# Folding the identity into the first set's subject weights, and making its adapter ranks 512 tokens at a time

**Profiler page.** How to read it: one execution, slowest core, us unless ns; L and a number is a source line. 1 busy time by engine, 2 the same in 40 slices (tenths; PEclk the granted TensorE clock), 3 DMA queues, 4 the chain that set the end, 5 groups by cost and what they waited for, 6 DMA issues and landing times.

```text
span 115.8 us, 2000 instructions
## 1 busy us (share of the span) xinstructions
PE 111.9 (97%) x601; PEld 99.2 (86%) x601; DVE 63.4 (55%) x147; ACT 49.8 (43%) x106; POOL 24.0 (21%) x77
## 2 busy tenths in 40 slices
PE   6999999999999999999999999999999999999990
PEld 6999888888888889999989888888888889999980
DVE  3657964867687776468594534433242243425531
ACT  4076666635768553236434163422432242333220
POOL 4788000062000040432631107000000000020240
PEclk9999999999999999999999999999999999999997
DMA  3999996894223443002316334100000000001102
GB/s 77 332 287 268 260 241 97 209 304 155 56 60 68 112 123 90 0 0 67 74 33 172 68 89 125 58 0 0 0 6 0 0 0 0 0 0 45 48 6 91
DMA packets 17932, 10.48 MB, mean 91 GB/s; under 512 B 9986, under 2 KB 17282, under 8 KB 17922
## 3 DMA queue, kind: packets, MB, share of 16 engines
q1 hardware_dynamic: 17634, 10.10, 33.9%
q10 hardware_dynamic: 288, 0.26, 0.8%
HBM read 8.26 MB, written 2.10 MB: 89 GB/s over the span
## 4 chain that ended last, share of the span: by engine, by line
PE 58%; issue 33%; POOL 3%; DVE 2%; POOLq 1%; ACT 1%; DVEq 0%
PE y_ps L690 4%; PE y_ps L692 4%; PE y_ps L691 4%; PE gate_ps L636 4%; PE gate_ps L638 4%; PE up_ps L638 4%; PE gate_ps L642 4%; PE up_ps L636 4%; PE up_ps L642 4%; PE gate_ps L546 3%; POOL out_sb L392 3%; PE gate_ps L577 2%; PE up_ps L653 1%; PE up_ps L651 1%; PE gate_ps L653 1%
## 5 line engine op out<-in xcount | busy, mean ns | idle before, releaser
L872 DVE TENSOR_TENSOR sg<-up_ps,sg 128x512 f32<-128x512 f32 x16 | 11.1, 692 | 25.6 <-PE up_ps L653 21.7
L470 ACT ACTIVATE hT_hi<-sg 128x512 fp32r<-128x512 f32 x16 | 10.1, 631 | 22.8 <-DVE sg L872 22.8
L690 PE MATMUL y_ps<-wdx,hT_hi 128*128 128x320 f32 (+1 forms) x64 | 19.8, 309 | 0.0
L691 PE MATMUL y_ps<-wdx,hT_hi 128*128 128x320 f32 (+1 forms) x64 | 19.7, 307 | 0.0
L692 PE MATMUL y_ps<-wdx,hT_lo 128*128 128x320 f32 (+1 forms) x64 | 19.7, 308 | 0.0
L382 POOL COPY ad_grp<-ad_raw 128x128 f32 x32 | 9.6, 341 | 44.8 <-DVE wdx L858 32.4
L464 ACT ACTIVATE sg<-gate_ps 128x512 f32<-128x512 f32 x16 | 9.6, 598 | 10.1 <-PE gate_ps L653 7.8
L876 DVE TENSOR_TENSOR hT_lo<-sg,hT_hi 128x512 fp32r<-128x512 f32 x16 | 11.0, 690 | 4.9 <-ACT hT_hi L470 4.9
L392 POOL TENSOR_TENSOR out_sb<-out_sb,x_tok 128x256 f32<-128x256 f32 x7 | 5.2, 739 | 41.0 <-ACT out_sb L482 41.0
L691 PEld LDWEIGHTS y_ps<-wdx,hT_hi 128*128 128x128 f32 x64 | 12.0, 188 | 0.1
L690 PEld LDWEIGHTS y_ps<-wdx,hT_hi 128*128 128x128 f32 x64 | 12.0, 188 | 0.1
(11 more groups left out here) (141 smaller groups left out, 209.9 us busy)
## 6 DMA issues: line engine op xcount, KB each, us to landing
w_raw<-in_Wg SPq DMA_DIRECT2D x4, 256.0 KB, 5.0
w_raw<-in_Wu SPq DMA_DIRECT2D x4, 256.0 KB, 5.5
b_raw<-in_B_all SPq DMA_DIRECT2D x8, 128.0 KB, 5.0
w_raw<-in_Wd SPq DMA_DIRECT2D x2, 512.0 KB, 6.1
bd_raw<-in_B_all SPq DMA_DIRECT2D x32, 32.0 KB, 1.8
out_dram<-x_blk SPq DMA_DIRECT2D x32, 32.0 KB, 1.6
x_tok<-out_dram SPq DMA_DIRECT2D x8, 128.0 KB, 2.3
out_dram<-out_sb SPq DMA_DIRECT2D x8, 128.0 KB, 1.7
```

What stands on the lines that cost most here:

```text
L470: act.activation(hT_hi[:, j % KK], sg[:, j % 2], ACT.Copy).then_inc(hT_hi_ready, 1)
L690: pe.matmul(ps, hT_hi[:, t, group(g)], hi, start=(start and t == ts[0]), stop=False, skip_group_check=True)
L691: pe.matmul(ps, hT_hi[:, t, group(g)], lo, start=False, stop=False, skip_group_check=True)
L872: dve.tensor_tensor(sg[:, j % 2], up_ps[j % 2][:], sg[:, j % 2], ALU.mult).then_inc(h_ready, 1)
```

**Starting point.**

- median of 3 runs: 117.94 us (117.38 to 117.96)
- profiled execution, its time: 117.6 us
- its span: 115.8 us
- TensorE busy: 111.9 us, 97% of the span
- VectorE, ScalarE, GpSimd busy: 63.4, 49.8, 24.0 us
- mean granted TensorE clock: 0.994

**Task.**

```
def reference(x, idx, w, Wg, Wu, Wd, Ag, Bg, Au, Bu, Ad, Bd):  # x: 32 x 32 x 256 f32, idx: 32 values of 0..7
    x = x + einsum('bct,bcd->bdt', x, w[idx])                 # w: 8 x 32 x 32
    def lora(h, W, A, B):                                       # A: 8 x in x 16, B: 8 x 16 x out
        return h @ W + (h @ A[idx]) @ B[idx]
    gate = lora(x, Wg, Ag, Bg)                                  # 256 -> 1024
    up   = lora(x, Wu, Au, Bu)                                  # 256 -> 1024
    return x + lora(silu(gate) * up, Wd, Ad, Bd)                # 1024 -> 256
```

**Patch.** For set 0 the kernel before transposes x into PSUM and adds the product with the plain diagonals to it; set 1 uses diagonals of w0 with ones added on their diagonal, and has no transposes. The change does in set 0 what set 1 does. `w0_one` is now made ahead of all diagonals, half by GpSimd and half by VectorE, and the 32-column identity is built directly by four selects. The ranks of set 0 are made as set 1's: one PSUM bank for gate and one for up, 512 tokens in a product, where they were two halves of 256 tokens that each held both. ScalarE takes all four x1 groups before it rounds A. One warm-up product less.

```diff
-    WARM, WARM_MORE = 8, 1
+    WARM, WARM_MORE = 7, 1
...
             if g < 2:
                 eng.wait_ge(zero_ready, 1)
-                eng.wait_ge(w0_in, 16)
+                eng.wait_ge(w0_one_ready, 2)
             elif g >= GU:
-                eng.wait_ge(w0_one_ready, 1)
                 eng.wait_ge(x1T_done, g - GU + 1)
-            whole = w0_rep if g < GU else w0_one
...
+        def add_ones(eng, half_n):
+            ns = slice(half_n * N // 2, (half_n + 1) * N // 2)
+            eng.wait_ge(ident_c_ready, SG)
+            eng.wait_ge(w0_in, 16)
+            eng.tensor_tensor(w0_one[:, ns], w0_rep[:, ns], ident_c[:].unsqueeze(1).to_broadcast([P, N // 2, C]), ALU.add
+                              ).then_inc(w0_one_ready, 1)
...
-            x1_hi(0)
-            x1_hi(1)
+            for g in range(GU):
+                x1_hi(g)
             a_round(0)
             a_round(1)
-            x1_hi(2)
-            x1_hi(3)
...
+            def rank_in(u):
+                if u == 1:
+                    pe.wait_ge(x1_blk_ready, GU)
+                pe.wait_ge(x1_hi_ready, GU * (u + 1))
                 for m in range(2):
+                    ps = xt_banks[u][m][:]
+                    hi, lo = ([half[:, m, k].rearrange("p r n -> p (r n)") for k in range(K)] for half in (a_hi, a_lo))
                     pe.wait_ge(a_hi_ready, m + 1)
+                    if u == 0 and m == 1:
+                        pe.wait_ge(table_own_ready, 1)
                     for k in range(K):
+                        pe.matmul(ps, hi[k], xs_hi[:, k], start=(k == 0), stop=False)
+                    pe.wait_ge(x1_lo_ready, GU * (u + 1))
                     for k in range(K):
+                        pe.matmul(ps, hi[k], xs_lo[:, k], start=False, stop=False)
                     pe.wait_ge(a_lo_ready, m + 1)
                     for k in range(K):
+                        mm = pe.matmul(ps, lo[k], xs_hi[:, k], start=False, stop=(k == K - 1))
                     mm.then_inc(xt_done, 1)
...
             pe.wait_ge(warm_ready, 1)
             warm(WARM)
-            turn_x(0)
-            l0(0)
+            for g in range(GU):
+                l0(g)
             spread_idx()
-            turn_x(1)
-            l0(1)
-            turn_x(2)
-            l0(2)
-            turn_x(3)
-            l0(3)
             warm(WARM_MORE)
             rank_in(0)
-            rank_in(1)
...
             for g, ns in zip(DVE_DIAG, first):
                 diagonal(dve, g, ns)
-            x1_lo(0)
-            x1_lo(1)
+            for g in range(GU):
+                x1_lo(g)
+            table_mask()
             a_rest(0)
             a_rest(1)
-            x1_lo(2)
-            x1_lo(3)
-            table_mask()
```

More of the change, by code:

```diff
@@ L33, in cond_resid_kernel @@
     TOK = GU * P
-    HT = TOK // 2
-    HS = HT // C
-    H = 2 * U
+    HS = TOK // C
     J = U * KK
-    WARM, WARM_MORE = 8, 1
+    WARM, WARM_MORE = 7, 1
     TAIL = 3
@@ L73, in cond_resid_kernel @@
         act_warm = sb("act_warm", [P, 1])
-        ident = sb("ident", [P, P])
         pe_warm = sb("pe_warm", [P, P])
@@ L88, in cond_resid_kernel @@
         a_lo = sb("a_lo", [P, 2, K, R, N], F32R)
-        xt = sb("xt", [P, 2, 2, HT])
+        xt = sb("xt", [P, 2, TOK])
         xt_hi = sb("xt_hi", [P, 2, TOK], F32R)
@@ L133, in cond_resid_kernel @@
         ident_step = sem("ident_step")
-        ident_ready = sem("ident_ready")
         row_ready = sem("row_ready")
@@ L204, in cond_resid_kernel @@
         wd_raw = w_raw[:, 0:NC // 2].rearrange("p c m k n -> p (c m k n)").rearrange("p (t d) -> p t d", d=D)
-        def half(h):
-            return slice((h % 2) * HT, (h % 2 + 1) * HT)
         def group(g):
@@ L218, in cond_resid_kernel @@
         idx_ps = up_ps[1][:, 0:S]
-        def xt_ps(h):
-            return up_ps[h % 2][:].rearrange("p (m t) -> p m t", m=2)
+        xt_banks = [up_ps, [spare_ps, side_ps]]
         def ad_cols(g):
@@ L348, in diagonal @@
                 last = eng.tensor_copy(w0_diag[at, g % GU, at],
-                                       whole[at, bass.ds(n, 1), :].rearrange("p a c -> p (a c)"))
+                                       w0_one[at, bass.ds(n, 1), :].rearrange("p a c -> p (a c)"))
             last.then_inc(diag_ready[0 if g in DVE_DIAG else 1], 1)
+        def add_ones(eng, half_n):
[4 more added lines that the diff above has]
+                              ).then_inc(w0_one_ready, 1)
         @block.gpsimd
@@ L354, in _ @@
             pool.iota(row[:], pattern=[[0, 1]], base=0, channel_multiplier=1).then_inc(row_ready, 1)
[L355 to L358, removed]
+            pool.memset(ident_c[:], 0.0).then_inc(ident_step, 1)
+            for s in range(SG):
+                pool.wait_ge(ident_step, s + 1)
+                ones = pool.affine_select(out=ident_c[:], in_=ident_c[:], compare_op=ALU.not_equal, fill=1.0,
+                                          base=-s * C, pattern=[[-1, C]], channel_multiplier=1)
+                ones.then_inc(ident_c_ready if s == SG - 1 else ident_step, SG if s == SG - 1 else 1)
             pool.memset(w0_diag[:], 0.0).then_inc(zero_ready, 1)
@@ L361, in _ @@
             first = [adapters(ENG.Pool, g) for g in POOL_DIAG[:2]]
-            pool.wait_ge(ident_ready, 1)
+            add_ones(pool, 1)
             for g, ns in zip(POOL_DIAG[:2], first):
                 diagonal(pool, g, ns)
[L365 to L370, removed]
             for g in POOL_DIAG[2:]:
@@ L417, in a_round, with ranks_hi @@
                                ).then_inc(a_hi_ready, 1)
[L419 to L425, removed]
+            def ranks_hi(u, m):
+                act.wait_ge(xt_ready, 2 * u + m + 1)
+                if u == 1 and m == 0:
                     act.wait_ge(gate_done, KK)
                     act.wait_ge(up_done, KK)
-                act.activation(xt_hi[:, m].rearrange("p (h t) -> p h t", h=2), xt[:, :, m], ACT.Copy
-                               ).then_inc(xt_hi_ready, 1)
+                act.activation(xt_hi[:, m], xt[:, m], ACT.Copy).then_inc(xt_hi_ready, 1)
             def weight_hi(m, t):
@@ L482, in final @@
                 act.activation(out_sb[:, g % 2], y_ps[g % 2][:, out_cols(g)], ACT.Copy).then_inc(y_taken, 1)
-            x1_hi(0)
-            x1_hi(1)
+            for g in range(GU):
+                x1_hi(g)
             a_round(0)
             a_round(1)
-            x1_hi(2)
-            x1_hi(3)
             weight_hi(0, 0)
             weight_hi(1, 0)
-            ranks_hi(0)
+            ranks_hi(0, 0)
             b_round(0)
-            ranks_hi(1)
+            ranks_hi(0, 1)
             weight_hi(0, 1)
@@ L518, in second_layer @@
                 if g - 1 == RANKS_AFTER:
-                    ranks_hi_of_set1(0)
-                    ranks_hi_of_set1(1)
+                    ranks_hi(1, 0)
+                    ranks_hi(1, 1)
                 final(g - 1)
@@ L551, in spread_idx @@
                 pe.matmul(idx_ps, one_row[:], idx_f[:], start=True, stop=True).then_inc(idx_spread, 1)
[L553 to L561, removed]
             def l0(g):
@@ L567, in l0 @@
                     pe.wait_ge(diag_ready[1], POOL_DIAG.index(g) + 1)
-                if g >= GU:
-                    pe.wait_ge(x_in[3], 16)
+                pe.wait_ge(x_in[(0, 1, 2, 2)[g] if g < GU else 3], 16)
                 if g >= GU + 2:
@@ L576, in l0 @@
                 for k in range(K):
-                    mm = pe.matmul(ps[:, k], x_by_k[:, k], w0_diag[:, g % GU], start=(g >= GU and k == 0), stop=True,
+                    mm = pe.matmul(ps[:, k], x_by_k[:, k], w0_diag[:, g % GU], start=(k == 0), stop=(k == K - 1),
                                    skip_group_check=True)
                 mm.then_inc(x1T_done, 1)
[L581 to L587, removed]
+            def rank_in(u):
+                if u == 1:
+                    pe.wait_ge(x1_blk_ready, GU)
+                pe.wait_ge(x1_hi_ready, GU * (u + 1))
@@ L588, in rank_in @@
                 for m in range(2):
+                    ps = xt_banks[u][m][:]
+                    hi, lo = ([half[:, m, k].rearrange("p r n -> p (r n)") for k in range(K)] for half in (a_hi, a_lo))
                     pe.wait_ge(a_hi_ready, m + 1)
+                    if u == 0 and m == 1:
+                        pe.wait_ge(table_own_ready, 1)
                     for k in range(K):
-                        pe.matmul(ps[:, m], a_hi[:, m, k].rearrange("p r n -> p (r n)"), xs_hi[:, k, at],
-                                  start=(m == 0 and k == 0), stop=False, skip_group_check=True)
@@ L593, in rank_in @@
-                pe.wait_ge(x1_lo_ready, 2 * (h + 1))
-                for m in range(2):
+                        pe.matmul(ps, hi[k], xs_hi[:, k], start=(k == 0), stop=False)
+                    pe.wait_ge(x1_lo_ready, GU * (u + 1))
                     for k in range(K):
-                        pe.matmul(ps[:, m], a_hi[:, m, k].rearrange("p r n -> p (r n)"), xs_lo[:, k, at],
```

(48 more changed lines are left out.)

**Effect.** Run time went down by 0.52%.

The changed kernel takes 117.23 us in the median (before 117.94), and the ratio is 0.9948, with a 95% interval of 0.9929 to 0.9968: 0.61 us less (0.0052 of 117.94). The ratios here leave out slow executions, four of the nineteen of the changed kernel (118.79 to 120.88 us) and two of the eight of the kernel with the ones folded in alone (118.50 and 118.77), and none of the kernel before, whose longest took 118.48; over all nineteen the mean is 117.86 us, before 117.88.

A forecast was written before the change was run, and what follows sets the result against it. TensorE, busy 97% of the span, was taken to bound the kernel; dropping transposes, less new waits, with shorter ranks moves the gate tile from 11.52 to 10.65 us, gaining 0.85 of 117.94: 117.1 us, range 116.2 to 118.8.

The forecast's parts named there:

- the four transposes of x: TensorE ahead of the first gate tile: the transposes go, 0.43 us for the first pair, some 1.2 us for all four.
- waits for the diagonals with ones: TensorE after warm-up: first diagonals ready at about 4.7 us, warm-up products ending at about 4.2, so half a microsecond idle.
- ScalarE's rounding: Ahead of the ranks: they wait for the last group's rounding, about 0.35 us, and half of A's, 0.6; start about 7.85.
- the gate tile starts at 10.65: First gate tile on TensorE: starts at 10.65 us instead of 11.52, for a gain of 0.85 us of 117.94.
- The four first-layer products: TensorE ahead of the ranks: four products of about 0.5 us each, 0.6 for the first; the last ends at 6.8.
- The diagonals: Made from w0 (lands about 3.15 us): half an addition, about 0.4, then copies of 0.24 each; first ready about 4.7.
- The ranks themselves: Rank products ahead of the gate tile: twelve passes of 512 columns for twenty-four of 256, 2.8 us instead of 3.16.
- The other side: Start of TensorE: idle half microsecond delays the clock's rise some 3 us, kernel about 119 us; slower by over 0.5%: 0.18.

**Why the prediction was right, and where its sum was off.**

**The direction and the mechanism held.** The forecast was that the four transposes of x would leave TensorE ahead of the first gate tile, that waits for the diagonals with ones and for ScalarE's rounding would give a part back, and that the tile's earlier start would be the gain. The prediction was 117.1 us in a range of 116.2 to 118.8, with 0.60 for faster; measured were 117.23 us and a ratio of 0.9948 (0.9929 to 0.9968). A second measurement gave 0.9979 (0.9940 to 1.0018), which is not clear of zero. The main cause of the gain is those four transposes. With the ones folded into w0 and the ranks left in halves, the kernel took 0.9934 (0.9901 to 0.9966) of the time before, and its first gate tile started at 10.67 us instead of 11.52. TensorE left its slow pace at about 5.2 us in both of these profiles.

**The start of the gate tile sets the end: held in each profile.** The tile started at 10.67, 11.57, 12.15 and 12.56 us in four kernels (the ones folded in alone, the whole change, the wider rank products alone, five warm-up products), 11.52 before; the last product of the program started at 111.73, 112.60, 113.18 and 113.59, 112.58 before. The differences agree within 0.03 us: TensorE has no slack behind that tile.

**The failed step: "the gate tile starts at 10.65", a gain of 0.85 us.** The profile of the changed kernel has 11.57, 0.92 later. Three terms make that up:

- The four first-layer products were put at 2.1 us (4.7 to 6.8) and took 2.65 (4.84 to 7.49), because eight of the sixteen passes ran 0.214 us apart and not 0.118. In the kernel with the folded ones alone, where TensorE sped up at about 5.2 us, the same four took 1.99; at that pace, an estimate, the tile of the whole change would start 0.66 us earlier, at 10.91. This is the largest term, 0.55 us, and it varies between executions: the executions of the changed kernel behind the two ratios had spans from 115.2 to 116.2 us.
- The ranks were to start 1.05 us behind the last first-layer product and started 1.27 behind it. Its terms there, 0.35 and 0.6 us behind 6.8, add to 7.75 and not to the 7.85 that it states. Measured, ScalarE took the last group 0.21 us behind the product and began to round A 0.49 behind it, and the ranks began 0.78 behind that, where the half of the rounding that they need was put at 0.6: the hand-overs between the engines were left out. Against the 1.05 stated that is 0.22 us.
- The diagonals came at 4.84 instead of 4.7, since GpSimd added its half at 3.34 to 3.80 and not right when w0 had landed at 3.1. That is 0.14 us.

The ranks themselves were right: 2.8 us forecast, 2.81 measured.

**That 117.1 came so near is in part luck.** In every profile the gate tile starts 104.2 to 104.3 us ahead of the end of the span, and the time of an execution of either kernel is 1.7 to 1.9 us more than its span. By these figures, an estimate, the medians of 117.94 and 117.23 us stand for a tile at about 11.9 and 11.2 us, and the shortest executions of the changed kernel (a span of 115.2) for one at about 10.95. Both starts in the sum, 11.52 and 10.65, were too early, by some 0.4 and 0.5 us, and most of that fell out of the difference.

**The change was taken as one gain, and it is a gain and a loss.** The prediction had the ranks waiting for ScalarE, but booked it only as a term and not against the twelve larger products it came with. With the ranks of 512 tokens alone (transposes left in) the kernel took 1.0047 (1.0020 to 1.0073), 0.55 us more than before: the products save 0.35 us (3.16 to 2.81), and TensorE waits 0.87 us for the rounded A, because all four x1 groups now stand ahead of it. The two halves multiply to 0.9981, within the interval of the second measurement of the whole (0.9979, 0.9940 to 1.0018). Rounding half of A earlier did not give it back (117.63 against 117.69 us on the same chip): the wait for ScalarE was gone, but the ranks took 3.13 us, with two groups of products starting just behind the rests that VectorE makes.

**The other side: the clock.** The prediction feared that half a microsecond of idle TensorE would put the speed-up off by 3 us, and the time to 119. In the two profiles of the changed kernel, with a pause of 0.41 us, it came at about 6.5 and 6.6 us, in that of before at about 5.2. But the pause is not shown to be the reason: with eight warm-up products it shrank to 0.24 us and the passes stayed slow to about 6.2, while the kernel of the folded ones alone had 0.53 us of pause and was fast from about 5.2. It seems to follow something outside the program: at the end of the span, behind TensorE's last product, the granted clock drops to 0.50, and this drop moves with the rise. In the kernel before, with eight warm-up products in the whole change, and in the two profiles of the whole change, the last product starts at 112.58 to 112.74 us, the rise lies at about 5.2, 6.2, 6.5 and 6.6 us, and the drop at about 114.4, 115.3, 115.6 and 115.9. What that something is, no run shows.

With five warm-up products TensorE idled 1.31 us, the passes of all four groups ran at the slow pace, the gate tile started at 12.56 us, all six executions took 118.61 us or more, and the ratio was 1.0135 (1.0110 to 1.0159), a part of which lies outside the span and is unexplained. Whether the changed kernel itself meets a rise that late is open, and it is no small matter. Four of its first nineteen executions took 118.79 to 120.88 us, with spans of 117.0 to 119.0, and two of eight with the ones folded in alone took 118.50 and 118.77; of the 63 executions of the kernel before none took over 118.48, of ten more of the changed kernel none over 118.11, and of twelve with eight warm-up products none over 118.02. No profile caught such an execution. Counting its four, the mean of the changed kernel, 117.86 us over nineteen, is no better than that of the kernel before, 117.88.

The rise lies anywhere from about 4.9 to 6.7 us in the seven profiles of kernels with seven or eight warm-up products, which all began at 1.06 or 1.07 us; the earliest is that of the wider rank products alone, where the two passes from 4.64 us took 0.33 us together and not 0.43. The Trainium skill (TensorE: Matmul & The Clock Gate, Part 1, on the HAM clock gate) says that the monitor behind the clock gate does not reset when a kernel starts, and that the moment at which the clock rises therefore varies from run to run. The traces agree.

**What to carry to other kernels.**

Where a wider product saves time on TensorE but needs all of its input, add up what its last input waits for before you add up what it saves; here 0.35 us was bought with a wait of 0.87. Make a change of two parts as two kernels: here one part alone gave as much as both (0.9934 against 0.9948 and 0.9979), and the other alone made the kernel slower (1.0047). A gain of half a microsecond near the start of a kernel is of the size by which the start itself varies, so one profile before and one after (115.8 and 115.8 us here) cannot show it. Look at the long executions too: the median fell by 0.71 us and the mean by nothing.

**What the runs showed of the hardware.**

- The granted clock of the profile reads 1.00 even from 0 to 4.6 us, where float32 passes of 128 columns are 0.22 us apart, and from about 6.7 us on, where they are 0.12 apart. A factor of nearly two fits the two clock levels, 1.2 and 2.4 GHz, but at the start only the spacing of the passes shows it. The mean of 0.994 of the kernel before comes from a drop to 0.50 at about 114.4 us, behind the last product.
- In the six profiles that show such a drop it stands 108.8 to 109.3 us behind the rise, though the rise itself varies from about 5.2 to 6.6 us.
- Four GpSimd selects on 128x32, each waiting for the one before it, took 1.28 us together, where one on 128x128 took 0.29 in the kernel before; half of the addition took GpSimd 0.46 us (the whole took 0.73) and VectorE 0.29.
- In four of six executions of the kernel with five warm-up products 2.6 to 3.0 us lay between the span (116.7 to 116.8 us) and the measured time (119.34 to 119.80), where the other kernels have 1.7 to 1.9. Nothing here says why.
